# A perceiver layer on one core: queries, pooling and routing placed between the attention batches

## What was changed

The first three stages become one function, `attend_and_route`, written out without hardware loops. A step `n` does batch `n` and, between its instructions, the pieces that are due: a group `c` has its pieces at fixed distances `K_...` behind its last batch, a query group at fixed steps ahead of its first. The last 512 tokens are two groups of 256 tokens. The pieces share the four banks of PSUM of the scores, and the group before the last uses the other four once the batches are over. `aT = spread * spread` and the product with the values go from VectorE to GpSimd; the loads are reordered.

```diff
+SIZES = [GT] * (TILES // GT - 1) + [GT // 2] * 2
+END = [(FIRST_TILE[c] + SIZES[c]) * BPT - 1 for c in range(NG)]
+K_STAT, K_SPREAD, K_LAST, K_SCALE = 1, 2, 3, 4
+K_WO, K_ST1, K_ROOT1, K_Z, K_ZT, K_KEYS, K_KATT, K_VALS = 5, 6, 7, 8, 9, 10, 11, 13
+K_SUM, K_EXK, K_INV, K_KW, K_R = 12, 13, 13, 15, 16
+K_BACK, K_ST2, K_ROOT2, K_X3, K_X3T, K_LOGITS, K_CHOOSE, K_GATES = 17, 18, 19, 20, 21, 23, 24, 25
+K_RANKS, K_PLACE, K_SCATTER = 26, 27, 28
+STEPS = B + K_SCATTER + GT
+Q_STATS, Q_NORM, Q_TURN, Q_MM0, Q_MM1 = 10, 12, 3, 4, 8
+def due(n, k):
+    return [c for c in range(NG) if END[c] + k == n]
...
+        # TensorE
+            def pieces(n):
+                if n < B:
+                    pe.wait_ge(s_biased, GROUPS * (n + 1))
+                for c in due(n, K_STAT):
+                    turn_stats(c, banks(c, n))
...
+            for n in range(STEPS):
+                if n < B:
+                    if n:
+                        wait_pieces_read(n - 1)
+                    scores(n)
+                if 0 < n <= B:
+                    weigh(n - 1)
+                if n + 1 < B:
+                    keys_of(n + 1)
...
+                pieces(n)
+                if n + 1 < B:
+                    values_of(n + 1)
+                if n < B:
+                    turn(n)
...
+        # VectorE
+            for n in range(STEPS):
+                if n < B:
+                    biased(n)
+                if 0 < n <= B:
+                    own_heads(n - 1)
...
+                for half in range(CH):
+                    for c in due(n, K_SUM + half):
+                        sum_weights(c, half)
+                for c in due(n, K_INV):
+                    invert_weights(c, 0, 1, False)
+                for c in due(n, K_INV + 1):
+                    invert_weights(c, 1, 2, True)
+                    invert_weights(c, 2, 3, False)
+                for c in due(n, K_INV + 2):
+                    invert_weights(c, 3, 4, True)
...
+                for c in due(n, K_CHOOSE):
+                    choose(c)
...
+                if n + 1 < B:
+                    low_k(n + 1)
+                if n < B:
+                    invert_sums(n)
...
+                if n < B:
+                    keep_prT(n)
...
         def experts(nc, d, m):
-                pool.wait_ge(m["s_wload"], 48 * (e + 1))
+                pool.wait_ge(m["s_wload"], 48 * e)
...
-                project_queries(nc, d, m)
-                cross_attention(nc, d, m)
-            pool_and_route(nc, d, m)
+        attend_and_route(nc, d, m)
```

More of the change, by code:

```diff
@@ new lines, in group_of, with stat_of, spread_of, half_of @@
+        def group_of(n):
+            return [c for c in range(NG) if n <= END[c]][0]
+        def stat_of(c):
+            return stat[:, c % 2, 0:KINDS * GROUPS * batches(c)]
+        def spread_of(c):
+            return spread_flat[:, 0:KINDS * CH * tokens(c)].rearrange("p (k c x) -> p k c x", k=KINDS, c=CH)
+        def half_of(t, c, half):
+            return t[:, tokens(c) * half:tokens(c) * (half + 1)]
+        def whole(t, c):
+            return t[:, 0:CH * tokens(c)]
+        def xtile(c, i, n=1):
+            return m["x"][:, FIRST_TILE[c] + i:FIRST_TILE[c] + i + n, :]
@@ L356, in _ @@
         @block.sync
         def _(sp):
-            def step(j):
-                if not (isinstance(j, int) and j == 0):
-                    for k in range(RING):
-                        n = RING * j + k
-                        sp.wait_ge(s_cl, n - RING + 1)
-                        load_context(sp, d, m, n, k)
-                sp.dma_start(d["ys"][bass.ds(YSHARE * j, YSHARE), :].rearrange("(a p) d -> p a d", p=YROWS),
-                             zeros[0:YROWS].unsqueeze(1).broadcast_to([YROWS, YSHARE // YROWS, D])).then_inc(s_yzero, 16)
@@ new lines, in _ @@
+            for n in range(RING):
+                load_ctx(n)
+            sp.wait_ge(s_negrb, 1)
+            sp.dma_start(d["rb"], negrb).then_inc(s_rbout, 16)
+            sp.wait_ge(s_rbout, 16)
+            rbv = d["rb"].rearrange("(g h) x -> h g x", g=GROUPS)
+            for t in range(T):
+                sp.dma_start(negbias[t:P - T + t + 1:T, :, :],
+                             rbv[:, :, T - 1 - t:T - 1 - t + S]).then_inc(s_bias, 16)
+            sp.dma_start(m["x"][:, GT:2 * GT, :], x[:, GT:2 * GT, :]).then_inc(s_x[1], 16)
@@ new lines, in _, with store_stats @@
+            for t, n in ((pwk, "pWk"), (pwka, "pWka"), (pwv, "pWv"), (gate, "gate")):
+                sp.dma_start(t[:], d[n].rearrange("(c p) n -> p c n", p=P)).then_inc(s_pool, 16)
+            sp.dma_start(vecs[:], d["vecs"]).then_inc(s_pool, 16)
+            sp.dma_start(m["x"][:, 2 * GT:TILES, :], x[:, 2 * GT:TILES, :]).then_inc(s_x[2], 16)
+            def store_stats(c):
+                sp.wait_ge(s_stk, c + 1)
+                after(sp, s_stin, 16 * 2 * HPG * c)
+                rows = KINDS * GROUPS * batches(c)
+                for h in range(HPG):
+                    sp.dma_start(d["stat"][h].rearrange("a b t -> (a b) t")[0:rows],
+                                 stT[0:rows, T * h:T * (h + 1)]).then_inc(s_stout, 16)
@@ new lines, in spread_stats @@
+            def spread_stats(c):
+                sp.wait_ge(s_stout, 16 * HPG * (c + 1))
+                after(sp, s_x1mm, pairs(c))
+                rows = KINDS * GROUPS * batches(c)
+                for h in range(HPG):
+                    src = (d["stat"][h].rearrange("a b t -> (a b) t")[0:rows]
+                           .rearrange("(k r b) t -> r k (b t)", r=2, b=batches(c)))
+                    for r in range(2):
+                        to = GD * r + DH * h
+                        sp.dma_start(spread_of(c)[to:to + DH].rearrange("p k c x -> p (k c) x"),
+                                     src[r:r + 1].broadcast_to([DH, KINDS * CH, tokens(c)])).then_inc(s_stin, 16)
@@ L414, in _ @@
-            low_ctx(1, 1)
-            masked_q(0, 0)
-            def step(j):
-                last = isinstance(j, int) and j == STEPS - 1
-                for k in range(RING):
-                    n = RING * j + k
-                    if not (isinstance(j, int) and j == 0 and k == 0):
-                        keep_last(n - 1, k - 1)
-                    if not (last and k >= RING - 2):
-                        low_ctx(n + 2, k + 2)
-                    if not (last and k == RING - 1):
-                        masked_q(n + 1, k + 1)
@@ new lines, in join_last @@
+            def join_last(c):
+                pool.wait_ge(s_stin, 16 * 2 * HPG * (c + 1))
+                pool.wait_ge(s_attn, END[c] + 1)
+                last = spread_of(c)[:, 1].rearrange("p c (b t) -> p c b t", t=T)
+                pool.tensor_tensor(last, last, vlast[:, :, FIRST_TILE[c] * BPT:END[c] + 1].unsqueeze(3)
+                                   .broadcast_to([P, CH, batches(c), T]), ALU.mult).then_inc(s_lastw, 1)
+                pool.wait_ge(s_lastw, c + 1)
+                pool.tensor_tensor(spread_of(c)[:, 1], attnT[:, c % 2, :, 0:tokens(c)], spread_of(c)[:, 1],
+                                   ALU.subtract).then_inc(s_joined, 1)
@@ new lines, in apply_values, with scatter @@
+            def apply_values(c):
+                pool.wait_ge(s_pooled, CH * (c + 1))
+                pool.wait_ge(s_vals, CH * (c + 1))
+                pool.tensor_tensor(whole(keys, c), whole(cum, c), whole(vals, c), ALU.mult).then_inc(s_r, 1)
+            def scatter(c, i):
+                pool.wait_ge(s_slot, c + 1)
+                pool.wait_ge(s_x3, c + 1)
+                alone(pool, m)
+                for k in range(TOPK):
+                    pool.indirect_dma_start(
+                        d["xs"], bass.IndirectOffsetOnAxis(slot[:, TOPK * i + k:TOPK * i + k + 1], 0),
+                        x3[:, c % 2, i, :], None).then_inc(s_scat, 16)
@@ new lines, in _ @@
+            pool.wait_ge(m["s_on"], 16)
+            q_root(0)
+            low_ctx(0)
+            low_ctx(1)
+            pool.wait_ge(s_klk, 1)
+            masked_q(0)
+            for n in range(STEPS):
+                if 0 < n <= B:
+                    keep_last(n - 1)
+                if n + 2 < B:
+                    low_ctx(n + 2)
+                if n + 1 < B:
+                    masked_q(n + 1)
+                if n == 0:
+                    q_root(1)
+                for q in q_due(n, Q_STATS, 1):
+                    q_root(q)
+                for c in due(n, K_ROOT1):
+                    scale_offset(c, 0)
+                for c in due(n, K_ROOT2):
+                    scale_offset(c, 1)
+                for c in due(n, K_LAST):
+                    join_last(c)
+                for c in due(n, K_SCALE):
+                    scale_attention(c)
+                for c in due(n, K_EXK):
+                    exp_keys(c)
+                for c in due(n, K_R):
+                    apply_values(c)
+                for i in range(GT):
+                    for c in due(n, K_SCATTER + i):
+                        if i < SIZES[c]:
```

(266 more changed lines are left out.)

1155 lines of the change are left out of this document (463 added, 692 removed).

## What the kernel has to compute

```python
x = x + xattn(layernorm(x), ctx)     # 16 heads of 16, relative bias, softmax over 257 rows, then wo
h = layer_norm(x) ...                # pooling, for each sequence of 32 tokens:
keys = h @ Wk.T + bk ; values = h @ Wv.T + bv
w = exp((keys @ Wka.T + bka) / 16) ; w = w / cumsum(w, axis=1)
x = x + cumsum(w * keys, axis=1) * values
x = x + moe(layernorm(x))            # 8 experts, the best 2 per token, 256 -> 1024 -> 256, silu gate
```

## The kernel as it stood

| | |
|---|---|
| device time, median of 3 | 1933.03 us |
| profiled execution | 1931.16 us, span 1929.3 us |
| TensorE busy | 1673.6 us (87%) |
| VectorE busy | 1066.9 us (55%) |
| ScalarE busy | 868.1 us (45%) |
| GpSimd busy | 872.9 us (45%) |
| HBM traffic | 65 GB/s over the span |

### Its profile

The page is one execution under the profiler, slowest core; times in us unless marked ns, Lnnn a source line. Parts: engine busy times, 40 slices in busy tenths (PEclk is TensorE's granted clock), DMA queues, the critical chain, the costliest instruction groups (busy, mean ns, idle before and its releaser), DMA issues. The chain is left out here.

```text
span 1929.3 us, 45354 instructions
## 1 busy us (share of the span) xinstructions
PE 1673.6 (87%) x12656; PEld 1454.1 (75%) x12657; DVE 1066.9 (55%) x2852; ACT 868.1 (45%) x2109; POOL 872.9 (45%) x1295
## 2 busy tenths in 40 slices
PE   6899999999999999927677653999999999999970
PEld 4799999999999999913444432888888888888860
DVE  6566666666666666615867765333333333333334
ACT  2577777777777777712333322222222222222220
POOL 1466666666666666523455553340403404303215
PEclk9999999999999999967777766999999999999995
DMA  4121122221112221153224013221202122002205
GB/s 156 46 61 56 56 56 56 58 64 56 56 56 57 60 56 56 45 113 45 33 59 67 30 57 123 93 85 35 93 29 92 39 83 92 27 27 75 67 28 163
DMA packets 100834, 125.80 MB, mean 65 GB/s; under 512 B 14224, under 2 KB 86336, under 8 KB 100800
## 3 DMA queue, kind: packets, MB, share of 16 engines
q1 hardware_dynamic: 87552, 82.92, 16.2%
q0 software_dynamic: 12672, 41.95, 6.4%
q10 hardware_dynamic: 576, 0.52, 0.1%
HBM read 92.31 MB, written 33.05 MB: 65 GB/s over the span
## 5 line engine op out<-in xcount | busy, mean ns | idle before, releaser
L386 POOL TENSOR_TENSOR ctxT_lo<-ctxT_all,ctxT_hi 128x512 fp32r<-128x512 f32 x128 | 164.1, 1283 | 278.7 <-PE psc L466 263.5
L545 ACT ACTIVATE pr<-rows,nmax 128x257 f32<-128x257 f32 x512 | 255.3, 500 | 69.2 <-DVE nmax L603 69.1
L92 PE MATMUL p<-w_hi,xT_hi 128*128 x568 | 235.5, 415 | 1.3 <-DVE xT_lo L1493 1.3
L92 PE MATMUL p<-w_hi,xT_lo 128*128 x568 | 224.6, 395 | 0.0
L92 PE MATMUL p<-w_lo,xT_hi 128*128 x568 | 223.5, 394 | 0.0
L1509 DVE TENSOR_TENSOR h<-g,p 128x512 f32<-128x512 f32 x142 | 97.7, 688 | 214.0 <-PE p L92 214.0
L603 DVE CUSTOM_DVE_ANT_0 rows<-psc,negbias_all 128x257 f32<-128x257 f32 x512 | 197.1, 424 | 15.6 <-PE psc L466 1.8
L1299 POOL CAST w_hi<-rows 128x2048 fp32r<-128x2048 f32 x21 | 39.1, 1898 | 346.1 <-PE py L92 336.4
L1497 DVE TENSOR_TENSOR hT_lo<-phT,hT_hi 128x512 fp32r<-128x512 f32 x142 | 98.2, 692 | 145.1 <-ACT hT_hi L1432 145.1
L1432 ACT CAST hT_hi<-phT 128x512 fp32r<-128x512 f32 x142 | 83.4, 587 | 203.5 <-PE phT L1363 193.9
L92 PE MATMUL pk<-ctxT_hi,wk_hi 128*128 128x256 f32 x512 | 157.9, 308 | 4.6 <-POOL ctxT_lo L386 4.6
(11 more groups left out here) (206 smaller groups left out, 4436.9 us busy)
## 6 DMA issues: line engine op xcount, KB each, us to landing
ctxT_all<-in_ctxT SPq DMA_DIRECT2D x128, 256.0 KB, 2.8
rows<-in_w POOLq DMA_DIRECT2D x24, 1024.0 KB, 8.4
ys_scratch<-zero_rows SPq DMA_DIRECT2D x32, 288.0 KB, 3.0
xt<-xs_scratch SPq DMA_DIRECT2D x71, 128.0 KB, 2.1
ys_scratch<-ysb SPq DMA_DIRECT2D x71, 128.0 KB, 1.7
stat_spread<-stat_scratch SPq DMA_DIRECT2D x64, 128.0 KB, 5.1
out_x<-x_all SPq DMA_DIRECT2D x8, 512.0 KB, 3.2
x_all<-in_x SPq DMA_DIRECT2D x1, 3072.0 KB, 14.5
```

The lines of the kernel that those rows point to most:

```text
L92: mm = pe.matmul(out, stationary[a], moving[b], start=(first and i == 0), stop=(last and i == len(EXACT) - 1))
L386: pool.tensor_tensor(ctxT[1][:, k % 2], raw[:, k % RING], ctxT[0][:, k % 2].bitcast(F32), ALU.subtract).then_inc(s_cl, 1)
L545: act.activation(pr[:, k % 2, g, :], sc[:, k % 2, g, :], ACT.Exp, bias=nmax[:, k % 2, g:g + 1], scale=-1.0, accum_out=rsum[:, k % 2, g:g + ...
```

## Forecast, written ahead of the run

TensorE was taken to bound the attention, latency the pooling and routing. Head 33, attention 752, pooling 126, queries 38, stalls 50, last chain 85 and experts 759 sum to 1843 us; forecast 1845 us, range 1800 to 1900.

## Timing with the edit

Run time went down by 6.8%.

The changed kernel took 1800.83 us, median of 4 runs (1798.86 to 1802.83), against 1932.87 us before: a ratio of 0.9317, 95% interval 0.9301 to 0.9333. The prediction was 1845 us with a range from 1800 to 1900.

A forecast was written before the change was run, and what follows sets the result against it.

The forecast's parts named there:

- The direction: Sign of the whole kernel's change: faster, at a chance of 0.92, against 0.06 for slower.
- the mechanism: Pooling and routing pieces run beside the attention batches, so their 348 us stage goes, except its last groups; TensorE's work stays.
- the stalls: In the batches, about three steps in sixteen hold the next scores back because of VectorE: 50 us.
- the TensorE work beside the batches: Pooling and query work moved into the attention at full clock: 126 us for pooling, 38 us for queries.
- the chain behind them: After the last batch, the last 256 tokens still run their whole chain alone: about 85 us.
- the head: Stretch before the attention: shrinks from 70 to about 33 us.
- The rival reason: In the batches with pieces, VectorE's lumps and waits between engines set the length; no chance given.
- VectorE's lumps: Uneven VectorE work in the batches: reciprocal 6.55 us per group, scans 2.3 us, statistics, routing chains; slack 1.9 us per batch.
- The routing chains: Routing work on VectorE beside the batches, counted among its lumps and estimated at 4 us.
- The experts: Stage after pooling and routing: untouched by the change, 759 us.
- The rival of the prediction: Every one of 128 batches waits 1.1 us (140 us), tail 120 us: about 1970 us; slower had chance 0.06.
- Code without loops: Attention batches written out: losing the loops should cost little.

## Review

### Why the prediction was right, and where its terms were off

The direction and the mechanism held, and the measured 1800.8 us lies only 0.8 us inside the lower edge of the range of 1800 to 1900 us. The point, 1845 us, was 44 us too slow, since nearly every term erred to the same side: the stalls by 20 us, the TensorE work beside the batches by 10, the chain behind them by 11, the head by 1.

The main cause of the gain: pooling and routing took 353.6 us in a stage of its own, in which TensorE, the engine that bounds the attention, was busy for 202.3 us at a granted clock of 0.71. Beside the batches the same pieces, and the queries from a head that shrank by 37.9 us, cost 184.1 us, of which 153.9 are TensorE work at a clock of 0.99; only 79.7 us are left behind the last batch. That TensorE sets the length of the batches with its pieces was shown directly: with the three pooling projections done twice, the kernel took 1873.7 us, 72.9 us more, and each batch that carries one pair of their products grew by the pair's 1.72 us, from 7.55 to 9.27 us. The rival reason, that VectorE's total work sets the time, fell: with nearly all of the reciprocal left out, 44 us of VectorE's work, the kernel took 1798.3 us, the same within its uncertainty. Two parts of the change were weighed alone and are needed for the full gain: the last 512 tokens as two halves (28 us) and two products moved from VectorE to GpSimd (26 us).

Point by point:

- The head was to shrink by 37 us: it shrank by 37.9.
- The TensorE work beside the batches was put at 164 us, 126 for pooling and 38 for queries. It measured 153.9 us. Some 7 us of the difference come from the batch itself: one without pieces takes 5.83 us in the new program and 5.89 in the old one. Why is open.
- The stalls were put at 50 us, 6 us in each round of sixteen batches, on the reckoning that three of the sixteen would wait for VectorE's lumps. This is the term that was mis-sized most: 31.2 us of idle time were measured, 30.1 more than before. The number of batches was nearly right, as four in a steady round wait, but together they wait about 3 us. The routing chains, which were counted among the lumps, cost nothing, since they stand in batches with 0.9 to 3.9 us of TensorE pieces, which stretch the batch for VectorE too. What did stall was the batch with a part of the reciprocal, a product and a scan but no piece for TensorE (1.5 us per round), and the batch after GpSimd's joins (0.6 to 3.1 us). The sum had no wait for GpSimd, and a third of the idle time, 10.6 us, was spent on it; 18.6 us were waits for VectorE.
- The chain behind the last batch was put at 85 us instead of 348, a fall of 263 us; it fell by 274.0, to 79.7 us. With the last 512 tokens as one group it took 106.4 us instead of 79.7, and the kernel 1828.6 us.
- The experts were to stay as they were: 753.9 us before, 753.4 after.
- The rival of the prediction, in which every batch waits 1.1 us and the kernel is slower than before, did not come. How near stalls were is shown by two runs. With VectorE's scans and statistics done twice, the kernel took 1856.5 us, 55.6 us more, although I had expected 29. With the two products that the change gave to GpSimd put back on VectorE, it took 1827.2 us. In both, many of the stalls of about 2 to 4 us came with a lower granted clock in the same or the next batch, so that 21.2 and 8.2 us were added to TensorE's busy time for the same instructions. In the changed kernel nearly all stalls stay short, and during the batches the clock fell only with a stall of 3.1 us (batch 116, 0.76) and in the last batch (0.75). Luck has a part in this: a stall of 2.6 us in batch 36 passed at a clock of 1.00.

On this last point the Trainium skill, in TensorE: Matmul & The Clock Gate, section on HAM oscillation, describes kernels in which waits between short stretches of work bring the array back to its low clock again and again. The runs here agree that waits bring the clock down (0.64 in the batch after a stall of 2.75 us, 0.86 in the batch of a stall of 2.1 us), though here single stalls in an otherwise busy stretch were enough.

Not tried: the queries alone put back ahead of the batches, other distances between the pieces, and the same overlap in hardware loops. What the spacing and the written-out form bring by themselves is therefore not separated.

### What to carry to other kernels

In this kernel a latency-bound stage set beside one that TensorE bounds cost about its TensorE work at full clock, and that can be expected elsewhere provided that each step's lump on every other engine stays under that step's slack. Count the slack per step and for every engine, GpSimd included, and put an engine's lumps into steps that carry a TensorE piece, as those are longer for all. A stall of 2 to 3 us can cost more than it lasts, as the clock may fall with it, so look at the largest lump and not only at the sum. Do not count on the gain from a smaller lump before the next engine's wait in that batch is known: here 44 us of VectorE's work less brought nothing. Halve the last unit of the pipeline: its chain runs alone, and here that was worth 28 us.

### What the runs showed of the hardware that was not expected

- GpSimd slows down beside VectorE instructions with two operands in SBUF: a pair of masks took 2.19 us instead of 0.75 beside a product and a scan, and a subtraction 2.33 instead of 1.28 us beside a product of 1.23 us (the first with most of the reciprocal left out, the second with the two products back on VectorE). The Trainium skill, SBUF — State Buffer, section "Who interferes with whom", says that a VectorE `tensor_tensor` with both inputs in SBUF contends with GpSimd's reads; the traces agree for that product.
- VectorE was held as well: the product for the pooled keys took 0.63 us in the changed kernel and 1.13 us where it ran beside GpSimd's masks, with most of the reciprocal left out.
- The granted clock of TensorE fell within one batch of a stall: 0.86 in the batch with a stall of 2.1 us (the two products back on VectorE), 0.82 and 0.64 in the batches behind stalls of 2.8 us (scans and statistics done twice), and it was back at 0.97 to 1.00 in the next batch.
- The length of the stall alone does not tell whether the clock falls: a stall of 2.6 us in the changed kernel (batch 36) passed at 1.00, and with the projections done twice a stall of 1.5 us (batch 30) was followed by a batch at 0.78, while five later stalls of the same length left it at 1.00.
- Code without loops over 128 batches ran at full pace: 5.83 us for a batch without pieces, TensorE busy throughout, against 5.89 us in the looped kernel.
